# Later additions, later offset loads and six-turn loops in a fused graph attention, with its flags made inside the projection

**Trace summary.** How to read it: one execution, slowest core, us unless ns; L and a number is a source line. 1 busy time by engine, 2 the same in 40 slices (tenths; PEclk the granted TensorE clock), 3 DMA queues, 4 the chain that set the end, 5 groups by cost and what they waited for, 6 DMA issues and landing times. The chain is left out here.

```text
span 11816.8 us, 146959 instructions
## 1 busy us (share of the span) xinstructions
PE 5605.6 (47%) x24419; PEld 4693.0 (40%) x24419; DVE 5734.6 (49%) x17261; ACT 2100.5 (18%) x5637; POOL 7390.7 (63%) x8009
## 2 busy tenths in 40 slices
PE   1344444447666664444466664444344444434444
PEld 1233333334555553333265564333333333333333
DVE  5633333334566664333466665444444444444444
ACT  1322222223222221000355452000000000000001
POOL 4577767770555554777165554777677767767772
PEclk9999975558656555555666665555555555555556
DMA  5122222223444441222255553222222222222221
GB/s 105 24 53 53 53 55 53 53 51 156 142 112 114 112 113 45 53 53 53 76 144 139 139 139 94 53 53 53 57 53 53 51 58 53 53 57 53 53 53 38
DMA packets 943961, 878.78 MB, mean 74 GB/s; under 512 B 445670, under 2 KB 788304, under 8 KB 937458
## 3 DMA queue, kind: packets, MB, share of 16 engines
q0 software_dynamic: 266240, 603.67, 19.3%
q1 hardware_dynamic: 664148, 252.56, 8.4%
q10 hardware_dynamic: 13344, 20.50, 1.0%
HBM read 778.91 MB, written 117.36 MB: 76 GB/s over the span
## 5 line engine op out<-in xcount | busy, mean ns | idle before, releaser
L344 PE MATMUL sums<-onehot,rows 128*128 128x128 f32 x11648 | 3016.9, 441 | 4342.9 <-DVE rows L359 2484.5
L344 PEld LDWEIGHTS sums<-onehot,rows 128*128 128x128 f32 x11648 | 2593.2, 328 | 4767.3 <-DVE rows L359 2673.2
L287 POOL DMA_INDIRECT rows<-Ftab,idx x3328 | 3140.1, 944 | 1058.8 <-issue 1004.2
L387 DVE TENSOR_TENSOR acc<-acc,sums 128x128 f32 (+1 forms) x6240 | 1789.9, 287 | 2468.2 <-PE sums L344 1801.6
L287 POOL DMA_INDIRECT rows<-Htab,idx x2496 | 2355.4, 944 | 879.9 <-issue 595.1
L359 DVE TENSOR_TENSOR rows<-rows,W 128x512 f32<-128x512 f32 x832 | 576.4, 693 | 1868.7 <-DMA rows<-Ftab,idx 1868.7
L622 POOL DMA_INDIRECT big<-Ktab,idx x832 | 787.3, 946 | 949.2 <-DMA idx<-kidx_groups 522.2
L84 DVE TENSOR_TENSOR onehot<-iota_near,dloc 128x512 f32<-128x512 f32 x1768 | 1204.6, 682 | 112.3 <-issue 111.9
L622 POOL DMA_INDIRECT big<-FTtab,idx x832 | 806.6, 969 | 702.4 <-DMA idx<-in_src_groups 410.3
L673 PE MATMUL sums<-onehot,big 128*128 128x128 f32 x3328 | 761.1, 404 | 207.2 <-ACT big L727 137.7
L658 PE MATMUL want<-win,spread 128*128 128x128 f32 (+1 forms) x3328 | 794.6, 412 | 107.9 <-ACT spread L745 89.7
(11 more groups left out here) (240 smaller groups left out, 5104.6 us busy)
## 6 DMA issues: line engine op xcount, KB each, us to landing
win<-Dtab SPq DMA_DIRECT2D x832, 68.0 KB
win<-Qtab SPq DMA_DIRECT2D x832, 64.0 KB
rows<-Ftab,idx POOLq DMA_INDIRECT x3328
Ktab<-kv SPq DMA_DIRECT2D x49, 1024.0 KB
rows<-Htab,idx POOLq DMA_INDIRECT x2496
idx<-in_src_groups SPq DMA_DIRECT2D x1664, 2.0 KB
headflags<-rowflags ACTq DMA_DIRECT2D x2, 10010.0 KB, 88.0
big<-Ktab,idx POOLq DMA_INDIRECT x832
```

The costliest lines, as they stand in the source:

```text
L287: nc.gpsimd.indirect_dma_start(rows[:, k, u, :], None, table, bass.IndirectOffsetOnAxis(ap=idx[:, k, u:u + 1], axis=0)).then_inc(fetched[k ...
L344: ins = nc.tensor.matmul(sums[:, k % BANKS, u, :], lhsT=rows[:, k, u, :], rhs=onehot[:, k, u, :], start=True, stop=True)
L387: nc.vector.tensor_tensor(a, a, sums[0:M, k % BANKS, u, :], ALU.add).then_inc(added, 1)
```

**Starting point.**

| | before |
|---|---|
| median of 3 runs | 11,829.88 us (11,818.95 to 11,837.76) |
| profiled execution, its own time | 11,818.57 us |
| its span | 11,816.8 us |
| mean granted clock of TensorE | 0.616 of full speed |
| PE busy (matrix products) | 5,605.6 us, 47% |
| PEld busy (weight loads, beside PE) | 4,693.0 us, 40% |
| DVE (VectorE) busy | 5,734.6 us, 49% |
| ACT (ScalarE) busy | 2,100.5 us, 18% |
| POOL (GpSimd) busy | 7,390.7 us, 63% |

**Task.**

```python
edge_index = jnp.stack([src, dst])
h = relu(_layernorm(x));  x = x + _L0_gnn_ref(h, edge_index, edge_weight, ...)
h = relu(_layernorm(x));  x = x + _L1_gnn_ref(h, edge_index, edge_type_8, node_type_4, ...)
h = relu(_layernorm(x));  x = x + _L2_gnn_ref(h, edge_index, ...)
h = relu(_layernorm(x));  x = x + _L3_gnn_ref(h, ..., src, dst)

# _L1_gnn_ref, typed attention; edges are sorted by dst
scores = jnp.sum(Q[dst] * k_t, axis=-1) / scale * mu[edge_type]
seg_max = jnp.maximum(segment_max(scores, dst), -1e9)
exp_s = jnp.exp(scores - seg_max[dst])
attn = exp_s / (segment_sum(exp_s, dst)[dst] + 1e-10)
out = segment_sum(V[src] * attn[:, None], dst)

# _L3_gnn_ref, 8 heads, before the first of five hops
e = jnp.sum(fh[src] * ft[dst] * attn_p, axis=-1) / D * log_in[dst][:, None]
tag = jnp.exp(e - segment_max(e, dst)[dst]) * sigmoid(gh[src] + gt[dst])
a = tag / segment_sum(tag, dst)[dst]
for _ in range(HOPS):
    f = (1 - ALPHA) * segment_sum(f[src] * a[..., None], dst) + ALPHA * feat0
```

**Modification.** In the fused stages VectorE adds the sums of group b = a - 1 in the slot in which TensorE makes those of a; the register load of the turn's offsets stands behind the first slot's row product instead of ahead of the turn, and begins one group earlier; the loop holds six turns instead of three. The flags stage is gone: VectorE makes the flags in six parts between the first steps of the typed attention's projection, SyncE stores them behind its other stores, and ScalarE issues the eightfold copies in the unweighted aggregation.

```diff
-def window_starts(nc, engine, env, turn, count=1):
+def window_starts(nc, engine, env, turn, count=1, before=0):
     _, starts = nc.values_load_multi_w_load_instructions(
-        env.starts[0:1, bass.ds(turn * TURN, count * TURN)], engines=(engine,), min_val=0, max_val=N_NODES,
+        env.starts[0:1, bass.ds(turn * TURN + GT - before, count * TURN)], engines=(engine,), min_val=0, max_val=N_NODES,
...
-def aggregate_phase(nc, env, table, scale, columns, clear):
+def aggregate_phase(nc, env, table, scale, columns, clear, beside=False):
...
+        if beside:
+            @block.scalar
+            def _(act):
+                for kind in range(2):
+                    act.dma_start(env.headflags[kind].rearrange("(t h) w -> t h w", h=HEADS),
+                                  env.rowflags[kind, 0:NT, :].unsqueeze(1).to_broadcast([NT, HEADS, FLAGW])
+                                  ).then_inc(env.flags_repeated, 16)
+                act.wait_ge(env.flags_repeated, 32)
...
-def flags_phase(nc, env):
...
         def every_turn(engine, body):
-            first, last = 2, 2 + (TURNS - 2) // LAPS * LAPS
+            step = 2 * LAPS
+            first, last = LAPS, LAPS + (TURNS - LAPS) // step * step
             for T in range(-1, first):
                 body(T, T % LAPS, T // LAPS)
-            with engine.Fori(0, (last - first) // LAPS) as it:
-                for j in range(LAPS):
-                    body(it * LAPS + first + j, (first + j) % LAPS, it + (first + j) // LAPS)
-            for T in range(last, TURNS + 2):
+            with engine.Fori(0, (last - first) // step) as it:
+                for j in range(step):
+                    body(it * step + first + j, j % LAPS, it * 2 + 1 + j // LAPS)
+            for T in range(last, TURNS + 3):
                 body(T, T % LAPS, T // LAPS)
...
-                if is_chunk(T - 2):
-                    starts = window_starts(nc, mybir.EngineType.DVE, env, T - 2)
-
-                def add(a, k, u):
-                    if not is_group(a):
+                starts = []
+
+                def add(b, k, u):
+                    if not is_group(b):
                         return
-                    dve.wait_ge(added, a * GT + u + 2 * GT)
+                    dve.wait_ge(added, b * GT + u + 2 * GT)
                     col = bass.ds(starts[k * GT + u], P)
-                    V.tensor_tensor(env.acc[:, col], env.acc[:, col], sums[:, k % 2, u, :], ALU.add).then_inc(added, 1)
+                    V.tensor_tensor(env.acc[:, col], env.acc[:, col], sums[:, (k + 1) % 2, u, :], ALU.add
+                                    ).then_inc(added, 1)
...
                     a = g - 2 * RING
+                    b = a - 1
...
                         V.tensor_tensor(head_rows, head_rows, want[:, k % 2, :, 0:F], ALU.mult).then_inc(multiplied, 1)
+                    if k == 0 and (is_chunk(T - 2) or is_group(b)):
+                        starts += window_starts(nc, mybir.EngineType.DVE, env, T - 2, 1, GT)
...
-                    if k == 0 and is_chunk(T - 2):
+                    if k == 1 and is_chunk(T - 2):
                         dve.wait_ge(weights_copied, T - 1)
-                        dve.wait_ge(added, a * GT + 2 * GT)
-                        col = env.acc[:, bass.ds(starts[0], 1)]
+                        dve.wait_ge(added, b * GT + 2 * GT)
+                        col = env.acc[:, bass.ds(starts[GT], 1)]
                         V.tensor_tensor(col, col, fading[:, :], ALU.mult).then_inc(rescaled, 1)
-                    if is_group(a):
-                        dve.wait_ge(summed, a + 1 + SLOTS)
-                        if k == 0:
+                    if is_group(b):
+                        dve.wait_ge(summed, b + 1 + SLOTS)
+                        if k == 1:
                             dve.wait_ge(rescaled, T - 1)
-                    add(a, k, 0)
+                    add(b, k, 0)
...
@@ project_phase
+            def store_flags(sp):
+                for kind, made, rows, tiles in ((1, kept_made, kept, tile_kept), (0, open_made, open_, tile_open)):
+                    sp.wait_ge(made, 1)
+                    sp.dma_start(env.rowflags[kind].rearrange("(b p) w -> p b w", p=P),
+                                 rows.rearrange("p (b w) -> p b w", b=RB)).then_inc(flags_stored, 16)
+                    sp.dma_start(env.tileflags[kind:kind + 1, :, :],
+                                 tiles.rearrange("p (j t) -> p j t", j=3)).then_inc(flags_stored, 16)
+                sp.wait_ge(flags_stored, 64)
...
             for n in range(-1, 2 * first):
                 step(at(n // 2, n % 2, n))
+                if aside is not None:
+                    aside(n + 1)
+            if aside is not None:
+                aside(2 * first + 1)
...
             steps(sp, step)
+            if att:
+                store_flags(sp)
...
+        def make_flags(dve, part):
...
+            if part == 0:
+                V.memset(kept_rows[:, :, 0:1], 0.0)
...
+                V.tensor_tensor(kept_rows[:, :, 1:P], d[:, :, 1:P], d[:, :, 0:P - 1], ALU.is_equal)
+                dve.wait_ge(sides_loaded, 32)
+                link(V.tensor_copy(sidesf[:, :, :], sides[:, :, :]))
...
+            if part == 5:
+                V.tensor_scalar(open_, kept, -1.0, BIG, ALU.add, ALU.mult)
+                V.tensor_scalar(tile_open, tile_kept, -1.0, BIG, ALU.add, ALU.mult).then_inc(open_made, 1)
...
-            steps(dve, step)
+            steps(dve, step, (lambda n: make_flags(dve, n)) if att else None)
...
         load_phase(nc, env)
-        flags_phase(nc, env)
         degrees_phases(nc, env)
...
-        aggregate_phase(nc, env, env.Htab, None, None, False)
+        aggregate_phase(nc, env, env.Htab, None, None, False, True)
```

More of the change, by code:

```diff
@@ L134, in load_phase @@
             (starts_all[:, :], I["starts"].to_broadcast([P, NT])),
-            (env.starts[0:1, 0:NT], I["starts"]),
+            (env.starts[0:1, GT:GT + NT], I["starts"]),
             (src_lin[:, :], I["src_groups"].rearrange("g p u -> (g p u)").rearrange("(a b) -> a b", a=P)),
@@ L181, in link @@
                 dve.wait_ge(vec_done, done[0])
+            V.memset(env.starts[:, 0:GT], 0)
+            V.memset(env.starts[:, GT + NT:], 0)
             V.memset(env.dloc[:, :], 0.0).then_inc(cleared, 1)
@@ L882, in body @@
                                                       scalar=carried[:, 0:1], in1=total[:, :], op0=ALU.mult, op1=ALU.add))
-                    add(a, k, 1)
+                    add(b, k, 1)
                     if here and k == 0:
@@ L899, in body @@
                                                       scalar=carried[:, 1:2], in1=total[:, :], op0=ALU.mult, op1=ALU.add))
-                    add(a, k, 2)
+                    add(b, k, 2)
                     if here and k == 1:
@@ L917, in body @@
                                                op0=ALU.mult, op1=ALU.mult).then_inc(share_made, 1)
-                    add(a, k, 3)
+                    add(b, k, 3)
                     if here and k == 0:
@@ L1553, in project_phase, with steps @@
             WQKV, WE, mu = weights
-        def steps(engine, step):
+            sides, sidesf, met = sb("sides", [P, RB, 2], I32), sb("sidesf", [P, RB, 2]), sb("met", [P, RB, 2])
+            sides_loaded, chain, open_made, kept_made, flags_stored = (sem(x) for x in (
+                "sides_loaded", "chain", "open_made", "kept_made", "flags_stored"))
+            flag_links = [0]
+            n_flags = RB * FLAGW
+            open_, kept = env.SC[:, 0:n_flags], env.acc[:, 0:n_flags]
+            ends = env.SC[0:1, n_flags:n_flags + 2 * NTR].bitcast(I32).rearrange("p (s t) -> p s t", s=2)
+            endsf = env.SC[0:1, n_flags + 2 * NTR:n_flags + 4 * NTR].rearrange("p (s t) -> p s t", s=2)
+            cont = env.W[0:1, 6 * NTR:7 * NTR + 1]
+            tile_open, tile_kept = env.W[0:1, 0:3 * NTR], env.W[0:1, 3 * NTR:6 * NTR]
+            def store_flags(sp):
[6 more added lines that the diff above has]
+                sp.wait_ge(flags_stored, 64)
+        def steps(engine, step, aside=None):
             def at(pair, odd, n):
@@ L1588, in _ @@
                              ).then_inc(weights_loaded, 16)
+                sp.dma_start(sides[:, :, :], env.ins["dst_sides"]).then_inc(sides_loaded, 16)
+                sp.dma_start(ends, env.ins["dst_ends"].unsqueeze(0)).then_inc(sides_loaded, 16)
                 sp.dma_start(mu[:, :], env.ins["L1_gnn_mu"].unsqueeze(0).to_broadcast([P, ETYPES])
@@ L1653, in _, with link @@
             steps(pe, step)
+        def make_flags(dve, part):
+            V = nc.vector
+            def link(ins):
+                flag_links[0] += 1
+                ins.then_inc(chain, 1)
+                dve.wait_ge(chain, flag_links[0])
+            kept_rows = kept.rearrange("p (b w) -> p b w", b=RB)
+            d = env.rowdstf
+            first, last = kept_rows[:, :, P + 1:2 * P + 1], kept_rows[:, :, 2 * P + 1:3 * P + 1]
```

(30 more changed lines are left out.)

**Forecast.** Two fused attention stages were taken as bound by VectorE and TensorE waiting for each other in turn, neither full. Terms 230 + 165 + 25 + 50 = 470 us off 11,830 gave 11,360 us, range 11,180 to 11,600.

**Outcome.** Faster: a run takes 5.2% less time than it did.

The changed kernel takes 11,206.12 us (median of 4 runs, 11,199.96 to 11,211.73) where the kernel before takes 11,824.86 us beside it: a ratio of 0.9475, 95% interval 0.9459 to 0.9492, 619 us less. The forecast was 11,360 us, 11,180 to 11,600 us.

What follows compares the result with a forecast made beforehand.

Steps and rivals of the forecast that it cites:

- this wait and what hangs on it: Fused stages: VectorE's additions wait for TensorE's same-slot sums, 340.1 us (46 turns) and 207.1 us (43 turns), delaying scans, shares, ratio.
- the share of the wait that was to come back: Fused stages: 60% of the first's wait, 230 us, and 65% of the second's, 165 us; then TensorE's own work limits.
- Six turns a loop: Second fused stage: half as many loop-backs take away half of the 65.9 us of stalls, 25 us.
- The moved load of offsets: Fused stages: loading the offsets behind the product puts the load under a wait, counted as nothing by itself.
- The flags: Flag stage: 69 us go, degree counts gain some 25; projection costs about 15, unweighted aggregation 30; net 50 us.
- The way to a slower time: TensorE's slots are the real limit, no wait returns, copies hold up gathers throughout: about 11,900 us; slower had chance 0.03.

**Why the prediction was right, and where it was too small.**

**The main cause is that VectorE adds the weighted sums one slot later.** Before, it came to the additions of a slot while TensorE was still making the sums of that slot, and stood idle for 673.6 us ahead of its 1,664 additions; after, for 44.7 us. Whole stages of the kernel before, the first and then the second (total us, times, longest):

```profile
DVE acc L796 <- PE sums L673: 387.7, 200, 3.2
```

```profile
DVE acc L796 <- PE sums L673: 250.8, 142, 2.7
```

With this one step put into the kernel before, the program fell by 517 us of the 619; with it alone undone in the changed kernel, 538 us came back (11,744 us against 11,206). The forecast had named this wait and what hangs on it. By stage times the later additions alone gave 519 us, where 395 us were counted; the longer loop and the moved load gave another 62 us, where 25 us were counted; the flags gave 36 us, where 50 us were counted.

**The step that failed is the share of the wait that was to come back.** The prediction counted 60% of it in the first fused stage, 230 us, and 65% in the second, 165 us (65% of its row's 4.8 us a turn is 163 us), since TensorE's own products would become the limit. The later additions alone gave 312 us of the 387.7 us that VectorE had waited in the first stage, 80%, and 207 of 250.8 us in the second, 82%. Two things were left out of the count.

- TensorE's products did not keep their length. In the first stage its same 4,784 products took 954.1 us of busy time before and 813.1 us after, 2.7 us less in each of 52 turns, as the granted clock rose from 0.59 to 0.69 (1.0 is 2.4 GHz, 0.5 is 1.2 GHz, and the records show only these two levels). That the clock is on the path was measured by itself: with extra products that nothing reads, put into two waits of TensorE in the changed kernel, the clock rose from 0.69 to 0.83 and the first stage fell from 1,170.6 to 1,093.9 us. That is 5.5 us for 0.01 of clock; twelve such products in one wait, in the kernel with the additions put back into the same slot, gave 14 us for 0.03, 4.8 us for 0.01, though a stage with unchanged code moved by 6 us there. By these, the rise of 0.10 is worth an estimated 50 us of the first stage's 339 us. In the second stage, where the clock rose from 0.66 to 0.72, its worth was not measured.
- That leaves some 30 us of the first stage's 312 (312 - 50 - 230) for wait that came back where TensorE was thought to be full. After the change TensorE still waits 2.0 us a turn for the shares there, so it was not the full limit; this remainder was not measured by itself.

The Trainium skill, "TensorE: Matmul & The Clock Gate", section "Part 1: The HAM clock gate", says that the array's default state is throttled and that activity releases it. The run with the extra products agrees: about 1,250 products more in the stage, clock 0.83 instead of 0.69, and less busy time (789 us instead of 813 us).

**Six turns a loop** were counted at 25 us, in the second stage only; half of the 65.9 us of stalls that the prediction halves would be 33 us. With three turns the program took 11,224 us, 18 us more: the second stage took 17.8 us more, the first 7.7 us, which is not clear of what a stage's time moves by itself. VectorE's stalls in the second stage were 16 of 3.6 us with three turns and 6 of 3.8 us with six; about half of the difference reaches the time.

**The moved load of offsets** was counted as nothing. With the load back ahead of the turn the program took 11,210 us, 4 us above the changed kernel and within the spread of its runs: most of the idle time only moves from the load to the next wait, 64 us less at one and 47 us more at the other in the first stage. But loop and load were counted apart, and together they are worth more: in the run with the later additions alone, which has neither, the two stages took 62 us longer than in the changed kernel. In the first stage the wait that takes up the load's time, for the scores, falls from 62.4 us to 15.4 us with the load put back, and is 14.3 us without the longer loop too: it has hardly anything left to take up a second stall. That reading comes from the waits; no run took the loop and the load out together and changed nothing else. The prediction has no term for the two together.

**The flags** were counted at 50 us net and gave 36 us by the two traces. No run undid this part alone; in the run with the later additions alone, which keeps the flags stage, the projection (257.9 us) and the unweighted aggregation (1,052.3 us) have about their old length. The stage of 67.8 us went, and the degree counts, whose small loads had waited behind the head copies (GpSimd waited 8.6 to 9.2 us at a time for them while the copies ran), became 19.6 us shorter. The projection became 18.4 us longer. Some 10 us of it lie among the first blocks, where the flags' operations stand between those with which VectorE feeds TensorE; 8 us lie at its end, where SyncE's stores of the flags come last and VectorE stands idle for 13.38 us before the next stage instead of 5.34 us (before, then after):

```profile
2996.79 0.23 DVE L754 CAST ident_b<-ident 128x128 bf16<-128x128 f32 x1 [5.34 <-PEq L73]
```

```profile
2926.87 0.23 DVE L685 CAST ident_b<-ident 128x128 bf16<-128x128 f32 x1 [13.38 <-DVEq L73]
```

The unweighted aggregation, where the copies now run, became 32.8 us longer. The first 100 us of that aggregation and a later 100 us, after the change (stretch, length, busy us and count of PE, PEld, DVE, ACT, POOL, clock, DMA share, GB/s):

```profile
4168.00:4268.00 100.00, 26.06 (x102) 22.79 (x103) 22.43 (x64) 0.00 (x0) 53.24 (x57) 0.50 1.07 201
...
4468.00:4568.00 100.00, 41.08 (x160) 35.62 (x160) 35.23 (x101) 0.00 (x0) 75.58 (x81) 0.50 0.22 53
```

With the copies beside it GpSimd issues 57 gathers where it otherwise issues 81, and the share of the DMA engines' time is 1.07 against 0.22 (1 is all of them busy). The Trainium skill, "DMA: Bandwidth & Descriptors", section "Queues, rings and completion order", says that a DMA engine takes turns between the queues that have work for it, packet by packet; the 57 gathers beside the copies agree with that, slowed and not stopped.

**The way to a slower time** that was named, TensorE's slots as the real limit with the copies on top, did not come: the copies cost 33 us, and the turn of the first stage fell from a mean of 28.4 to 21.7 us.

**What to carry to other kernels.**

Where two engines wait for each other in turn, look for a result that is used in the step in which it is made, and use it one step later if its buffer allows it: here the double buffer of sums was already there, and one slot of distance gave 517 us by itself. Count what comes back by the whole wait first, and take off only what a row shows as the next wait; the products of an engine that stands still less can get shorter too. Loads and loop ends that lie beside another wait can look cheap one at a time, as that wait takes up their time once: here they cost 8 and 25 us of stage time singly, and 62 us together.

**What the runs showed of the hardware that was not expected.**

Useless work made a stage shorter. With 24 small bf16 products more a turn, in two waits of TensorE, the stage fell by 77 us, as its clock rose from 0.69 to 0.83; in the changed kernel without them, the eight passes of a window product took 2.07 us at the lower level of the clock and 1.15 us at the higher in the same stage:

```profile
3505.52 2.07 PE L589 MATMUL want<-win,spread 128*128 128x128 f32 x8
...
3514.45 1.15 PE L589 MATMUL want<-win,spread 128*128 128x128 f32 x8
```

A filling of one wait only, in the old order, gave a clock of 0.61 instead of 0.58 and 14 us. The degree counts with their small loads had taken 19.6 us longer beside the 20 MB of copies; the unweighted aggregation with its gathers takes 32.8 us longer beside the same copies.
